# One program in two token halves between a convolution and the second attention

### Which function is being tuned?

```python
x = x + jnp.tanh(g_xattn[0]) * _L0_xattn_ref(_layernorm(x), ctx_768, ...)   # ends: film, s4d convolution, FFN, norm
x = x + jnp.tanh(g_ffn[0]) * _L0_ffn_ref(_layernorm(x), U1, V1, b1, U2, V2, b2)   # rank 32, hidden 512, gelu (tanh form)
x = x + jnp.tanh(g_xattn[1]) * _L1_xattn_ref(_layernorm(x), ctx_768, ...)   # 16 heads of 8, starts with q = x @ wq + bq
```

```python
t = t + gelu(layernorm(t, g_ffn, b_ffn) @ W1 + b1) @ W2 + b2      # 128 -> 512 -> 128
out = layernorm(t, g_norm_out, b_norm_out)
```

### What does the change do?

The four programs become one. From the convolution on, tokens are worked in two halves of four tiles: twelve lag steps (four for the first half, eight for the second) instead of eight, and every later norm, layer and projection once per half. A norm's root is found on VectorE by a bit estimate and two Newton steps, except the first one; some of the scalings move to ScalarE. The low-rank layer's U1, V1, V2 are stored four times over the partitions, so that its matmuls take 32 rows or 32 columns of the array each; its bias b2 is added by a matmul. The query layout takes four passes of twelve matmuls, four row groups at a time, into full 128-partition drains by ScalarE and VectorE; `Q1` is half as large. Table loads are placed by one-column activations (`warm`). The store of the query levels to memory moves into a branch that does not run here. The second attention reads `Q1` by another index and is otherwise as before.

```diff
+    def half_rstd(h):
+        c = slice(4 * h, 4 * h + 4)
+        v, r, q = vare[:, c], rstd[:, c], square[:, c]
+        dchain(V.tensor_scalar(v, mv[:, c, 1], LN_EPS, None, ALU.add))
+        dchain(V.tensor_scalar(r.bitcast(I32), v.bitcast(I32), -0.5, RSQRT_BITS, ALU.mult, ALU.add))
+        for down, base in ((RSQRT_FIRST, RSQRT_FROM), (RSQRT_LAST, RSQRT_LAST_FROM)):
+            dchain(V.tensor_tensor(q, r, r, ALU.mult))
+            dchain(V.scalar_tensor_tensor(q, q, -down, v, ALU.mult, ALU.mult))
+            dchain(V.scalar_tensor_tensor(r, q, base, r, ALU.add, ALU.mult))
...
+    def half_norm_act(dst, src, h, ready, count, done):
+        C.wait_ge(ready, count)
+        for t in range(4 * h, 4 * h + 4):
+            C.activation(dst[:, t, :], src[:, t, :], ACT.Identity, bias=nmr[:, t:t + 1],
+                         scale=rstd[:, t:t + 1]).then_inc(done, 1)
...
-                pe.wait_ge(S("low_sb"), 1)
-                for tb in range(NB):
-                    for f in range(NF):
-                        if tb:
-                            pe.wait_ge(S("hid7"), (tb - 1) * NF + f + 1)
-                        M.matmul(ps[:, f, :], v1w[:, f * P:(f + 1) * P], lowT[:, tb * TB:(tb + 1) * TB],
-                                 start=True, stop=True).then_inc(S("hid7_ps"), 1)
-                for tb in range(NB):
-                    pe.wait_ge(S("hid7"), (tb + 1) * NF)
-                    for f in range(NF):
-                        last = M.matmul(ps[0:RANK, 6 + tb, :], u2[:, f, :], hid[:, tb, f, :], start=f == 0, stop=f == NF - 1)
...
-                for j in range(H1 // 2):
-                    four = slice(32 * (j // 2), 32 * (j // 2 + 1))
-                    if j >= QP:
-                        pe.wait_ge(S("q1_low"), j - QP + 1)
-                        pe.wait_ge(S("q1_high"), j - QP + 1)
-                    for lv in range(LEVELS):
-                        pe.wait_ge(S("q1_split"), lv + 1)
-                        for tb in range(NB):
-                            last = M.matmul(ps[:, 2 * (j % QP) + tb, :], qsel[four, j % 2, lv, :],
-                                            ql[four, lv, tb * TB:(tb + 1) * TB], start=lv == 0, stop=lv == LEVELS - 1,
-                                            tile_position=(32 * (j // 2), 0))
...
+    LAGS = [(0, m) for m in reversed(range(NT // 2))] + [(1, m) for m in reversed(range(NT))]
+    def lag_blocks(half, m):
+        lo, hi = max(m, 4 * half), 4 * half + 4
+        return lo, hi
...
+            for n, (half, m) in enumerate(LAGS):
+                lo_, hi_ = lag_blocks(half, m)
+                if n == len(LAGS) - 1:
+                    pe.wait_ge(S("spec_x_ready"), 2)
+                    pe.wait_ge(S("xl"), 4)
+                    turn(xn, 0, S("xlT_ps"))
+                for k, table in enumerate((IFS, IFI, IFN)):
+                    pe.wait_ge(S("prod_ready"), 3 * n + k + 1)
+                    last = M.matmul(ps[:, half, (lo_ - 4 * half) * D:(hi_ - 4 * half) * D],
+                                    dft[:, table, :], prod[:, n % NPROD, k, 0:hi_ - lo_, :],
+                                    start=k == 0 and n in (0, NT // 2), stop=m == 0 and k == 2, skip_group_check=True)
+                last.then_inc(S("prod_used"), 1)
+            def hidden6(h):
+                pe.wait_ge(S("wT6"), h + 1)
+                for f in range(NF):
+                    if h:
+                        pe.wait_ge(S("hid6"), f + 1)
+                    M.matmul(ps[:, 4 + f, :], w1[:, f * P:(f + 1) * P], wT[:, cols(h)],
+                             start=True, stop=True).then_inc(S("hid6_ps"), 1)
+            def out6(tiles):
+                for t in tiles:
                     for f in range(NF):
...
+                        last = M.matmul(ps[:, t // 4, (t % 4) * P:(t % 4 + 1) * P],
+                                        hid6[:, t // 4, f, (t % 4) * P:(t % 4 + 1) * P], w2[:, f, :],
                                         start=f == 0, stop=f == NF - 1)
...
+                return last
+            pe.wait_ge(S("w1_scaled"), 1)
+            pe.wait_ge(S("b1c_ready"), 1)
+            hidden6(0)
+            pe.wait_ge(S("w2_in"), 16)
+            pe.wait_ge(S("hid6"), NF)
+            out6((0, 1))
+            pe.wait_ge(S("xl"), NT)
+            turn(xn, 1, S("xlT_ps"))
+            out6((2, 3)).then_inc(S("out6_ps"), 1)
+            hidden6(1)
+            pe.wait_ge(S("hid6"), 2 * NF)
+            out6((4, 5, 6, 7)).then_inc(S("out6_ps"), 1)
+            pe.wait_ge(S("low_in"), 16 * (1 + 2 * NF + 4))
+            pe.wait_ge(S("ones_row"), 1)
+            for h in range(NB):
+                pe.wait_ge(S("xn6"), 4 * (h + 1))
+                turn(xn, h, S("xn6T_ps"))
+                pe.wait_ge(S("wT7"), h + 1)
+                pe.wait_ge(S("out6_read"), h + 1)
+                M.matmul(ps[:, h, :], u1[:, :, :], wT[:, cols(h)], start=True, stop=True).then_inc(S("low_ps"), 1)
+                pe.wait_ge(S("low_sb"), h + 1)
+                for f in range(NF):
+                    r = slice(RANK * f, RANK * (f + 1))
+                    if h:
+                        pe.wait_ge(S("hid7"), f + 1)
+                    M.matmul(ps[:, 4 + f, :], v1w[r, :], lowT[r, cols(h)], start=True, stop=True,
+                             tile_position=(RANK * f, 0)).then_inc(S("hid7_ps"), 1)
+                M.matmul(ps[:, h, :], ones_row[0:1, :], b2r[0:1, :, :], start=True, stop=False, skip_group_check=True)
+                pe.wait_ge(S("hid7"), NF * (h + 1))
+                for f in range(NF):
+                    last = M.matmul(ps[RANK * f:RANK * (f + 1), 2 + h, :], u2[:, f, :], hid7[:, h, f, :], start=True, stop=True,
+                                    tile_position=(0, RANK * f))
+                last.then_inc(S("low2_ps"), 1)
+                pe.wait_ge(S("low2_sb"), h + 1)
+                for t in range(4 * h, 4 * h + 4):
+                    last = M.matmul(ps[:, h, (t % 4) * P:(t % 4 + 1) * P], lowT2[:, t * P:(t + 1) * P], v2w[:, :],
+                                    start=False, stop=True, skip_group_check=True)
                 last.then_inc(S("out7_ps"), 1)
...
+            for h in range(NB):
+                pe.wait_ge(S("xn7"), 4 * (h + 1))
+                turn(xn, h, S("xn7T_ps"))
+                pe.wait_ge(S("wT8"), h + 1)
+                pe.wait_ge(S("out7_read"), h + 1)
+                M.matmul(ps[:, h, :], wq1[:, :], wT[:, cols(h)], start=True, stop=True).then_inc(S("q1_ps"), 1)
+            pe.wait_ge(S("qsel_in"), 16)
+            pe.wait_ge(S("hid7"), 2 * NF)
+            for n in range(2 * NB):
+                h, par = divmod(n, 2)
+                base = 0 if n == 3 else 4
+                if n in (1, 2):
+                    pe.wait_ge(S("q1_low"), n)
+                    pe.wait_ge(S("q1_high"), n)
+                if n == 3:
+                    pe.wait_ge(S("q_whole"), 2)
+                for lv in range(LEVELS):
+                    pe.wait_ge(S(f"q_level{lv}"), h + 1)
+                    for k in range(4):
+                        four = slice(32 * k, 32 * (k + 1))
+                        last = M.matmul(ps[:, base + k, :], qsel[four, par, lv, :], ql[four, lv, cols(h)],
+                                        start=lv == 0, stop=lv == LEVELS - 1, tile_position=(32 * k, 0))
+                last.then_inc(S("q1_turned"), 1)
+            pe.wait_ge(S("bound_ready"), 1)
+            pe.wait_ge(S("q1_low"), 3)
+            M.matmul(ps[0:1, 4, 0:P], bound[:, :], ident[:, :], start=True, stop=True).then_inc(S("bound_ps"), 1)
...
+            half_norm_act(xn, xt, 0, S("xl_offsets"), 1, S("xl"))
+            act.wait_ge(S("b1c_ready"), 1)
+            for h in range(NB):
+                act.wait_ge(S("xlT_ps"), h + 1)
+                C.copy(wT[:, cols(h)], ps[:, 2 + h, :]).then_inc(S("wT6"), 1)
+                for f in range(NF):
+                    act.wait_ge(S("hid6_ps"), NF * h + f + 1)
+                    C.activation(hid6[:, h, f, :], ps[:, 4 + f, :], ACT.Gelu, bias=b1c[:, f:f + 1]).then_inc(S("hid6"), 1)
+            C.activation(warm[:, :], ones[:, :], ACT.Gelu_apprx_tanh)
+            act.wait_ge(S("low_in"), 16 * (1 + 2 * NF + 4))
+            for h in range(NB):
+                half_norm_act(xn, x_sb, h, S("x1_offsets"), h + 1, S("xn6"))
+                act.wait_ge(S("xn6T_ps"), h + 1)
+                C.copy(wT[:, cols(h)], ps[:, 2 + h, :]).then_inc(S("wT7"), 1)
+                act.wait_ge(S("low_ps"), h + 1)
+                C.copy(lowT[:, cols(h)], ps[:, h, :]).then_inc(S("low_sb"), 1)
+                for f in range(NF):
+                    act.wait_ge(S("hid7_ps"), NF * h + f + 1)
+                    C.activation(hid7[:, h, f, :], ps[:, 4 + f, :], ACT.Gelu_apprx_tanh, bias=b1c7[:, f:f + 1])\
+                        .then_inc(S("hid7"), 1)
+                act.wait_ge(S("low2_ps"), h + 1)
+                C.copy(lowT2[:, cols(h)], ps[:, 2 + h, :]).then_inc(S("low2_sb"), 1)
```

(188 more changed lines are left out.)

536 lines of the change are left out of this document (189 added, 347 removed).

### Where does the old version spend its time?

The page is one execution under the profiler, slowest core; times in us unless marked ns, Lnnn a source line. Parts: engine busy times, 40 slices in busy tenths (PEclk is TensorE's granted clock), DMA queues, the critical chain, the costliest instruction groups (busy, mean ns, idle before and its releaser), DMA issues. The chain is left out here.

```text
span 1791.6 us, 23346 instructions
## 1 busy us (share of the span) xinstructions
PE 1529.9 (85%) x8229; PEld 593.5 (33%) x8229; DVE 1373.1 (77%) x2850; ACT 1331.0 (74%) x1373; POOL 156.4 (9%) x153
## 2 busy tenths in 40 slices
PE   5689788988888887577659999999999999995996
PEld 3464244544545545534221111111111111113342
DVE  7777999999999999554356888888888878862334
ACT  5736778888888777422239999999999999993442
POOL 3750111102011110010000000000000000000000
PEclk8869899999999998678659999999999999997998
DMA  3440769779688697553000000500230000003200
GB/s 113 130 133 0 153 138 225 158 159 227 151 199 180 145 226 183 135 143 96 4 18 1 1 1 8 71 1 1 30 49 1 1 1 1 1 1 101 95 0 12
DMA packets 70419, 147.64 MB, mean 82 GB/s; under 512 B 22121, under 2 KB 40770, under 8 KB 69370
## 3 DMA queue, kind: packets, MB, share of 16 engines
q0 software_dynamic: 13616, 75.73, 21.1%
q1 hardware_dynamic: 56250, 69.50, 14.1%
q10 hardware_dynamic: 432, 0.85, 0.1%
HBM read 56.82 MB, written 14.02 MB: 40 GB/s over the span
## 5 line engine op out<-in xcount | busy, mean ns | idle before, releaser
L2028 ACT ACTIVATE ex<-ps 128x2048 f32<-128x2048 f32 x460 | 675.6, 1613 | 4.8 <-PE ps L1950 2.9
L1996 PE MATMUL ps<-ex,V 128*9 128x512 f32 x2980 | 418.6, 596 | 2.5 <-ACT o L2021 2.3
L853 PE MATMUL ps<-K,qst 128*128 128x512 f32 (+1 forms) x832 | 392.0, 602 | 31.3 <-ACT srow L923 22.0
L1054 DVE MAX8 cand<-srow 128x8 f32<-128x200 f32 (+1 forms) x1024 | 319.7, 361 | 8.8 <-ACT srow L923 8.7
L1950 PE MATMUL ps<-Q,K 52*128 52x512 bf16 x1632 | 286.6, 385 | 27.1 <-ACT ex L2028 20.6
L1014 DVE SCALAR_TENSOR_TENSOR both<-srow,top,both 128x1536 f32<-128x1536 f32 (+1 forms) x128 | 239.7, 1873 | 22.1 <-ACT both L940 22.1
L923 ACT COPY srow<-ps 128x1024 f32<-128x1024 f32 (+1 forms) x224 | 205.0, 923 | 45.6 <-PE ps L853 41.1
L940 ACT ACTIVATE both<-srow,shift 128x1536 f32<-128x1536 f32 (+1 forms) x128 | 209.5, 1639 | 22.5 <-DMA both<-both 21.0
L853 PEld LDWEIGHTS ps<-K,qst 128*128 128x128 f32 x832 | 149.9, 197 | 166.7 <-issue 115.6
L1950 PEld LDWEIGHTS ps<-Q,K 52*128 52x128 bf16 x1632 | 55.3, 94 | 407.5 <-ACT ex L2028 370.5
L2042 DVE TENSOR_SCALAR part<-ps 128x512 f32<-128x512 f32 x110 | 76.0, 691 | 119.9 <-PE ps L1950 69.1
(11 more groups left out here) (342 smaller groups left out, 1590.7 us busy)
## 6 DMA issues: line engine op xcount, KB each, us to landing
both<-both POOLq DMA_DIRECT2D x69, 768.0 KB, 8.8
v_ring<-v_rows SPq DMA_DIRECT2D x84, 256.0 KB, 4.9
both<-both POOLq DMA_DIRECT2D x23, 898.0 KB, 13.1
K<-k_parts SPq DMA_DIRECT2D x48, 204.0 KB
k_parts<-kl SPq DMA_DIRECT2D x12, 384.0 KB, 2.6
shares<-share_rows SPq DMA_DIRECT2D x8, 512.0 KB, 7.9
V<-v_rows SPq DMA_DIRECT2D x4, 900.0 KB, 6.3
v_rows<-v1g SPq DMA_DIRECT2D x12, 288.0 KB, 3.6
```

The costliest lines, as they stand in the source:

```text
L853: last = M.matmul(ps[:, BANK_OF[item] + b, 0:c1 - c0], qst[:, h, :], K0[:, c0:c1], start=True, stop=True)
L1054: last = V.max(eight, srow[:, n % SLOTS, c0:c1])
L1996: last = M.matmul(out, V1[:, quad % 2, g, VW * j:VW * j + VW], moving, start=g == 0, stop=False, tile_position=(0, 32 * j))
L2028: C.activation(ex1[:, s:s + n, :], ps[:, b:b + n, :], ACT.Exp)\
```

### How long did it take before?

| | us |
|---|---|
| median of 3 runs | 1792.21 (1791.32 to 1792.8) |
| profiled execution, its own time | 1793.38 |
| its span | 1791.6 |
| TensorE / VectorE / ScalarE busy in the span | 1529.9 / 1373.1 / 1331.0 |
| convolution's first product to the first score of the second attention | 798.31 to 937.83 |

### Faster or slower?

New time over old: 0.9765, so faster.

The median went from 1792.51 to 1748.52 us (1746.73 to 1753.45, four runs), a ratio of 0.9765 with a 95% interval of 0.9748 to 0.9783: 44 us faster, where 1749 was predicted. The profiled span went from 1791.6 to 1747.4 us.

A forecast was written before the change was run, and what follows sets the result against it. Between convolution and second attention a serial chain of engines waiting for each other, not throughput, was taken as the bound; 8 + 22 + 9 + 5 = 44 us, less about 1, gave 1749 us, range 1739 to 1761.

The forecast's parts named there:

- The convolution keeps its 23 us: Convolution: products keep their number of columns, TensorE still needs about 23 us; one half's transposes among them end them about 2 us later.
- The first layer ends at about 843 us: First feed-forward layer: halves overlap behind the convolution, so its second half is done at about 843 instead of 851.7 us; 8 us saved.
- A Newton root costs about 1.5 us: Norms: a Newton root takes about 1.5 us on VectorE, but no trip to ScalarE and no table load.
- the low-rank term: Low-rank layer: four matmuls run together, activations set the pace, some 12 us a half, end near 868 instead of 899.6; 22 saved.
- The query layout saves 9 us: Query layout, 44 matmuls in 13.77 us before: four passes with full-height drains save about 9 us.
- the halved split and three program borders: Ahead of the second attention: halving the query split and dropping three borders between programs save 5 us.
- VectorE becomes the chain's engine: Whole stretch: VectorE does every norm and both halves in order, which takes about 1 us off the saving.
- The other side: Row groups run one after another at the low clock, each half pays every hand-over; stretch grows 6 us, 1798 us; slower 0.02.

### Why the prediction came out, and where it was off

The main cause of the 44 us is that a chain in which the engines took turns over all 1024 tokens was cut in two halves, so that one engine's work on a half lies under another engine's work on the other, and that the low-rank matmuls and the query layout run four at a time in row and column groups of the array; no single part brought most. The time from the convolution's first sum to the second attention's first score fell from 140.3 to 98.0 us. Undone one at a time, norming the first half under the second half's convolution is worth 10.1 us of it, starting the low-rank layer while VectorE norms the second half 9.2, the row and column groups of the low-rank layer 9.7, the query layout in four passes 5.9 to 9.3, Newton steps instead of Sqrt 4.1 or, at an equal clock, an estimated 7.

With 9.3 for the layout the five add up to 42.4, about the 42.3 gained. That is partly chance: parts undone alone need not cost what they brought together. The two that lie in the low-rank layer cost 18.9 us together, where it gained 17.4; 3.3 us of the run with the old layout come from an order of matmuls that the kernel before didn't have; and the clock hid an estimated 2.7 us of what Sqrt costs.

Point by point:

- The convolution keeps its 23 us and its matmuls end about 2 us later: from the first to the last they took 25.4 us (798.36 to 823.78) instead of 23.5, so 1.9 longer. They still ended only 0.7 us later after the first sum (26.6 instead of 25.9), because they began 1.2 us behind it instead of 2.4: the granted clock around their start was 1.00 (797 to 800 us), 0.70 in the kernel before. No run shows that the change did that.
- The first layer ends at about 843 us instead of 851.7, 8 us earlier: it ended at 840.4, 11.2 us earlier. Of the 2.6 us between forecast and time, 1.7 are the convolution, which ended at 823.8 and not at some 825.5, and 0.9 the layer behind it (16.6 us instead of 17.5). The layer was 11.5 us shorter than before, and part of that is the clock: with no pause after the convolution it stayed at 1.00 (0.61 in the pause of before, 0.86 in its first layer). With the first half held back alone, TensorE idled 6.46 us and the same hidden matmuls took 5.90 instead of 3.60 us.
- A Newton root costs about 1.5 us on VectorE and no trip or table load: eight instructions took 815.52 to 817.06 us, 1.54; with Sqrt put back alone a root came 3.6 us after its variance, waiting for Gelus and a table load, and the stretch grew by 4.1.
- The step that failed is the low-rank term: "the activations, four per half, set the pace", some 12 us a half, 22 us saved. Four matmuls did run together (2.09 us; without the groups 7.19), but the pace was that of TensorE's serial steps at the lower clock. From its first scaling to its last matmul, a half took 15.6 and 15.8 us. In the first, TensorE's steps (transposes, U1, V1, U2, V2) were 9.3 us, and ScalarE's scalings, copies and activations 5.8, of which the activations were 2.4; the saving was 17.4. With unread matmuls put into TensorE's waits the granted clock stayed at 1.00 instead of 0.50, and the layer took 23.0 instead of 30.6 us: the term would have been 25. So 12 us a half is what the layer takes only at the full clock, though the 0.56 of before had been quoted. For this term the prediction named the row groups alone; undone alone they cost 9.7 us, and the overlap with VectorE costs as much.
- The query layout saves 9 us, the halved split and three program borders 5: the 14.1 us saved behind the low-rank layer match the sum, but not its parts. By the traces 5.9 are the layout from the last split to the last drain (15.2 to 9.3), 3.5 the split, and 4.6 the norm, transposes and projection ahead of it, as only the second half is still to be normed there, and half of the tokens to be transposed and projected behind that. The three borders lie in other pieces and are small: TensorE started 0.31 to 0.33 us after the result that it needed (831.32 to 831.65, 834.64 to 834.95, 868.95 to 869.26), where 0.05 to 0.07 pass without a border, so about 0.8 us in all. The halved split, the scalings on ScalarE, the placed table loads and the missing borders were not run by themselves.
- VectorE becomes the chain's engine, for 1 us: in the first layer it hardly waits (1.36 us for the first half's output, none for the second's), in the low-rank layer it waits 6.52 and 8.77. No run isolates the 1 us.
- The other side, row groups that run one after another, did not come: they ran side by side.

So the forecast of 43 us saved was met in part by luck: its first-layer term came out 3 us larger, its low-rank term 5 us smaller, the 5 us for split and borders were made up of something else in the main, and 1.9 us came from outside the stretch.

The Trainium skill, page "TensorEngine Tiling (Array Packing)", section "Key Properties", says that different tiles of the array can load weights and multiply in parallel. The trace agrees: 2.09 against 7.19 us for V1 in row groups, both at a granted clock of 0.50, and 1.93 against 5.41 us for U2 in column groups, where the clock rose during the serial ones.

### What carries over to other kernels?

Where engines take turns over the whole of a small input, two halves pay when the second half's work on one engine lies under the first half's on another; check by holding the first half back with one changed wait. In such a chain the same matmul can take twice as long in one stretch as in another (2.08 us against 1.12 for U1), so size each step at the granted clock that the profile shows for that stretch, and look at the pauses ahead of it. Steps that follow each other on one engine in program order gain little from halves among themselves: ScalarE's two low-rank chains overlap by 2.2 us. A run that undoes one part can bring a cost of its own, as the old query layout did; compare the piece with the kernel before too.

### What did the runs show of the hardware?

- The granted clock fell to 0.50 (1.2 GHz) and stayed there from 846 to 880 us after TensorE had stood idle 3.25 us ahead of the transposes and then waited at each hand-over. With unread matmuls in these waits it stayed at 1.00 (2.4 GHz), and added work made the stretch 7.7 us shorter.
- The work just ahead did not tell when the clock rises. With Sqrt put back, TensorE had idled 4.79 us before the first half's U2; then U2, V2, the transposes and the second half's U1 started at the same distances as in the changed kernel (6.24 us from U2 to U1), yet U1 took 1.12 us at a granted clock of 0.99, and 2.08 us at 0.50 in the changed kernel.
- Without row groups TensorE worked unbroken from 855.25 us at 0.50, and the clock rose to 1.00 only at about 868 us, while U2's serial matmuls ran; by 878 us it was back at 0.50. So four serial V1 matmuls took 7.19 us in the first half and 4.06 us in the second, and the loss was 9.7 us and not the 10 to 16 expected.
- A table switch cost 1.31 us: the last Gelu ended at 838.83 us and Sqrt started at 840.14, with a load of 1.28 between. The Trainium skill, page "ScalarE: Activation LUTs", section "What ACT_TABLE_LOAD costs", states about 1283 ns for the load, which agrees, and 2.66 us for a switch with its drain, which this trace doesn't show; the measurement decides here.
